# The first self attention's query weights, loaded as two contiguous halves with four query products behind each

**Profile.** The page is one execution under the profiler, slowest core; times in us unless marked ns, Lnnn a source line. Parts: engine busy times, 40 slices in busy tenths (PEclk is TensorE's granted clock), DMA queues, the critical chain, the costliest instruction groups (busy, mean ns, idle before and its releaser), DMA issues.

```text
span 202.7 us, 4100 instructions; the slowest of 8 cores (200.7 to 202.7 us)
## 1 busy us (share of the span) xinstructions
PE 185.9 (92%) x1690; PEld 151.9 (75%) x1690; DVE 113.8 (56%) x217; ACT 113.4 (56%) x190; POOL 60.2 (30%) x78
## 2 busy tenths in 40 slices
PE   0598979999999999999999999999999999998994
PEld 0585968768888878988887799688667677776793
DVE  4138866977865747573223235644897894760131
ACT  2026556668777777578798366442312547465522
POOL 6801047895314422422257154121400000000010
PEclk9999999999999999999999999999999999999999
DMA  5999990000000000000000000000000000000000
GB/s 86 292 316 323 229 301 21 6 0 0 2 0 3 0 0 0 3 0 0 0 0 5 0 0 0 3 0 0 3 2 0 3 3 0 3 3 3 3 0 13
DMA packets 3458, 8.25 MB, mean 41 GB/s; under 512 B 784, under 2 KB 1296, under 8 KB 3440
## 3 DMA queue, kind: packets, MB, share of 16 engines
q1 hardware_dynamic: 3296, 7.93, 13.8%
q10 hardware_dynamic: 144, 0.07, 0.1%
HBM read 7.92 MB, written 0.07 MB: 39 GB/s over the span
## 4 chain that ended last, share of the span: by engine, by line
PE 79%; DVE 10%; ACT 4%; DMA 3%; issue 2%; POOL 1%; SPq 0%; DVEq 0%; POOLq 0%
PE ps L1192 6%; PE ps L1063 5%; PE ps L609 5%; PE ps L616 5%; PE ps L667 5%; PE ps L610 5%; PE ps L669 5%; PE ps L668 4%; PE ps L674 4%; PE ps L528 3%; DMA sa_wq<-in_sa_wq 3%; PE ps L351 3%; PE ps L1263 3%; DVE pmax L548 3%; PE ps L1264 2%; PE ps L295 2%
## 5 line engine op out<-in xcount | busy, mean ns | idle before, releaser
L647 POOL TENSOR_TENSOR p_lo<-pT,p_hi 125x448 fp32r<-125x448 f32 x20 | 23.8, 1192 | 40.9 <-ACT p_hi L643 40.9
L624 ACT ACTIVATE pT<-ps 125x448 f32<-125x448 f32 x48 | 26.1, 544 | 13.6 <-PE ps L616 12.6
L636 ACT ACTIVATE pT<-ps 125x2016 f32<-125x2016 f32 (+1 forms) x11 | 18.7, 1699 | 17.5 <-PE ps L1192 17.5
L643 ACT CAST p_hi<-pT 125x448 fp32r<-125x448 f32 x48 | 27.2, 568 | 1.4
L555 DVE TENSOR_REDUCE pmax<-ps 128x1 f32<-128x500 f32 x30 | 19.9, 676 | 11.7 <-PE ps L528 11.6
L647 DVE TENSOR_TENSOR p_lo<-pT,p_hi 125x448 fp32r<-125x448 f32 x28 | 18.5, 659 | 12.3 <-ACT p_hi L643 11.9
L322 POOL TENSOR_TENSOR rstd<-var,neg_half 128x1 f32<-128x1 f32 x6 | 3.3, 557 | 73.8 <-DVE var L304 73.8
L1097 DVE TENSOR_REDUCE pmax<-ps 112x1 f32<-112x500 f32 x30 | 18.5, 672 | 4.7 <-PE ps L1063 4.6
L609 PE MATMUL ps<-q_lo,c_hi 96*125 96x448 f32 x48 | 18.2, 380 | 0.0
L667 PE MATMUL ps<-p_hi,cv_hi 125*97 125x448 f32 x48 | 17.8, 370 | 0.1
L616 PE MATMUL ps<-q_hi,c_hi 97*125 97x448 f32 x48 | 17.7, 369 | 0.0
(11 more groups left out here) (192 smaller groups left out, 364.8 us busy)
## 6 DMA issues: line engine op xcount, KB each, us to landing
ctxa<-in_ctx SPq DMA_DIRECT2D x2, 594.0 KB, 10.8
full<-in_full SPq DMA_DIRECT2D x1, 535.0 KB, 13.1
sa_wq<-in_sa_wq SPq DMA_DIRECT2D x1, 512.0 KB, 6.4
sa_wk<-in_sa_wk SPq DMA_DIRECT2D x1, 512.0 KB, 7.3
sa_wv<-in_sa_wv SPq DMA_DIRECT2D x1, 512.0 KB, 8.5
sa_wo<-in_sa_wo SPq DMA_DIRECT2D x1, 512.0 KB, 10.3
ca_wq<-in_ca_wq SPq DMA_DIRECT2D x1, 512.0 KB, 12.9
ca_wo<-in_ca_wo SPq DMA_DIRECT2D x1, 512.0 KB, 16.4
```

The costliest lines, as they stand in the source:

```text
L624: act.activation(pT[g % DEPTH], ps[0:KP, 2 + g % 3, 0:HS], ACT.Exp, scale=scale).then_inc(sem(n + ".p"), 1)
L643: act.copy(p_hi[g % DEPTH][:, :], pT[g % DEPTH][:, :]).then_inc(sem("ca0.ph"), 1)
L647: eng.tensor_tensor(p_lo[g % DEPTH][:, :], pT[g % DEPTH][:, :], p_hi[g % DEPTH][:, :].bitcast(F32), ALU.subtract).then_inc(sem("ca0" + sig ...
```

**Starting point.**

- time, median of 3 runs: 204.17 us (204.13 to 204.76)
- time of the profiled execution: 204.47 us
- its span, slowest core (core 6): 202.7 us
- spans of cores 0 to 7: 200.7, 201.2, 200.8, 201.1, 201.4, 200.7, 202.7, 200.9 us
- TensorE busy: 185.9 us, 92% of the span
- VectorE, ScalarE, GpSimd busy: 56%, 56%, 30%
- granted TensorE clock, all cores: 1.000
- sa_wq, issue to landing, core 6: 6.4 us
- sa_wk, sa_wv, issue to landing, core 6: 7.3 us, 8.5 us

**Reference program.**

```python
def _attention(xq, xkv, wq, wk, wv, wo, bo):        # 16 heads of 64
    q = (xq @ wq).reshape(B, S, N_HEADS, D_HEAD)    # wq: 128 x 1024
    k = (xkv @ wk).reshape(B, T, N_HEADS, D_HEAD)
    v = (xkv @ wv).reshape(B, T, N_HEADS, D_HEAD)
    attn = softmax(einsum('bihd,bjhd->bhij', q, k) * D_HEAD ** -0.5)
    return einsum('bhij,bjhd->bihd', attn, v).reshape(B, S, D_ATTN) @ wo + bo

h = _layernorm(x, ln1_g, ln1_b)
x = _attention(h, h, sa_wq, sa_wk, sa_wv, sa_wo, sa_bo) + x
h = _layernorm(x, ln2_g, ln2_b)
x = _attention(h, cond_emb, ca_wq, ca_wk, ca_wv, ca_wo, ca_bo) + x
... # feed-forward, then the second layer
```

**Modification.** The query weights lie in HBM as two contiguous blocks of 128 x 512 instead of one of 128 x 1024, and are loaded by two DMAs of 256 KB in place of one of 512 KB, each with its own semaphore. TensorE waits for the first block before query product 0 and for the second before query product 4. The tile sa_wq in SBUF, the products, their order and their signals stay as they were. The other loads follow in the same order, one issue later.

```diff
--- before.py
+++ after.py
@@ -258,7 +258,9 @@
 
         def load(sp):
             sp.dma_start(x_in[:, :], a["x"]).then_inc(sem("x_in"), 16)
-            sp.dma_start(sa_wq[:, :], a["sa_wq"]).then_inc(sem("sa_wq_in"), 16)
+            for j in range(2):
+                of = slice(j * 4 * D, (j + 1) * 4 * D)
+                sp.dma_start(sa_wq[:, of], a["sa_wq"][j]).then_inc(sem(("sa_wq_in", "sa_wq_rest")[j]), 16)
             sp.dma_start(sa_wk[:, :], a["sa_wk"]).then_inc(sem("sa_wk_in"), 16)
             sp.dma_start(sa_wv[:, :], a["sa_wv"]).then_inc(sem("sa_wv_in"), 16)
             sp.dma_start(mask_k[:, :, :], a["mask_k"]).then_inc(sem("mask_k_in"), 16)
@@ -348,6 +350,8 @@
             for bank, w, who in ((0, sa_wq, "q"), (2, sa_wk, "k")):
                 pe.wait_ge(*upto(f"sa_w{who}_in", 16))
                 for m in range(PAIRS):
+                    if who == "q" and m == 4:
+                        pe.wait_ge(*upto("sa_wq_rest", 16))
                     mm = pe.matmul(ps[:, bank + m // 4, (m % 4) * 128:(m % 4 + 1) * 128], w[:, m * 128:(m + 1) * 128],
                                    hT[:, :], start=True, stop=True)
                     if m % 4 == 3:
@@ -1765,7 +1769,7 @@
                                 for n, k in COLS], axis=1),
         "rows": np.stack([w(n) for n in ROWS]),
         "vb": w("L1_xattn_qkv_b")[2 * D:3 * D],
-        "sa_wq": w("L0_xattn_sa_wq"), "sa_wk": w("L0_xattn_sa_wk"), "sa_wv": w("L0_xattn_sa_wv"),
+        "sa_wq": np.stack(np.split(w("L0_xattn_sa_wq"), 2, axis=1)), "sa_wk": w("L0_xattn_sa_wk"), "sa_wv": w("L0_xattn_sa_wv"),
         "sa_wo": blocks(w("L0_xattn_sa_wo")),
         "ca_wq": w("L0_xattn_ca_wq"), "ca_wkT": blocks(w("L0_xattn_ca_wk").T),
         "ca_wv": np.pad(ca_wv, ((0, WPAD - ca_wv.shape[0]), (0, 0), (0, 0))),
```

**Forecast.** The slowest core, core 6, whose chain starts with the query-weight load, was taken to bound the kernel. An earlier product start takes 0.6 to 0.9 us off it, with two limits; predicted 203.5 us, 0.3% faster, range 202.8 to 204.3 us.

**Outcome.** Change in run time: -0.65%.

The changed kernel takes 203.18 us, against 204.23 us for the kernel before in the same comparison: a ratio of 0.9935, with a 95% interval of 0.9916 to 0.9954. One of its six runs, of 223.56 us, was in the slow state and counts in the median but not in the ratio, so that the medians differ by 1.05 us while the ratio stands for 1.3 us. The profiled execution took 203.28 us with a slowest span of 201.5 us.

What follows compares the result with a forecast made beforehand.

Steps and rivals of the forecast that it cites:

- What is won ahead of the products reaches the end nearly whole: Behind the query and key products: cores run alike, core 6 ending products 1.1 and 1.9 us later, spans 1.3 and 2.0 longer.
- TensorE stood 0.9 us for the weights alone on the slowest core: Before core 6's query products: hT ready at 6.69 us, weights landed at 7.56, TensorE idle about 0.9 us for them.
- The first half lands at 6.2 to 7.0 us, and products start at 6.8 to 7.1: Query-weight load on core 6: landing of the first 256 KB and resulting product start, estimated from the whole load's 6.4 us.
- The other cores become the bound 1.3 us below: Limit on the gain: other cores, at most 201.4 us, bound the time; some do not wait for query weights.
- a sum made on a single core: The forecast gain ahead of the products, summed on core 6: 0.6 to 0.9 us off that core.
- Part of an earlier start can go into more products at the slow pace: Limit in query and key products: core 0 starts 1.3 us before core 2, ends no earlier; 6.37 against 5.14 us.
- The second half may land as late as 8.6 us, and the keys' weights should be there: During query products: second half by 8.6 us causes no stand; key weights, issued 0.4 us later, ready for keys at about 10.4.
- The way to the slower side: Query-weight loads: second half lands later than the whole did, TensorE stands between halves, 204.9 us; slower by over 0.3%, chance 0.08.

**Why the prediction was right.**

The change makes the kernel 0.65% faster (ratio 0.9935, 0.9916 to 0.9954; medians 203.18 us in place of 204.23). The main cause: TensorE's first products waited for the whole load of the query weights on 6 of 8 cores, by 0.96 us on the slowest, and after the change 7 of 8 (6 of 8 when it was traced again) start as soon as the other operand, the transposed tokens hT, is there. That this wait is the cause, and that hardly more can be had from it, is shown by a kernel whose query products read a constant tile and wait for no query weights: it takes 203.07 us, 0.9939 (0.9923 to 0.9955) of the time before.

The mechanism was forecast rightly and the size at half: 0.3% was predicted. The steps that made the forecast too small were the landing of the first half and the bound that the other cores were to set.

- **"What is won ahead of the products reaches the end nearly whole": right.** In the traces of before and after, 188.4 to 188.7 us lay between the end of the query and key products and the end of the span, on every core. (In a second trace of the changed kernel it was 188.8 to 189.0 on four cores whose granted clock was 0.996 or 0.997.) With the first product held behind the key weights as well, the mean start moved from 6.74 to 8.75 us, the same 188.4 to 188.5 us followed, and the kernel took 205.85 us, 0.87% more.
- **"TensorE stood 0.9 us for the weights alone on the slowest core": right for that execution.** The slowest core's span fell by 1.2 us, from 202.7 to 201.5. Of the earlier start (7.70 to 6.25, 1.45 us), 0.96 us is this wait; the other 0.49 us is an hT that was ready earlier (6.69 against 6.20), since the tokens landed 2.6 instead of 3.1 us after issue. The change doesn't touch that load, and one core of the kernel without query weights had its tokens only after 3.2 us, so no gain is counted from it. The products themselves took 0.19 us more.
- **"The first half lands at 6.2 to 7.0 us, and products start at 6.8 to 7.1": the term that was mis-sized.** It was taken from the whole load's 6.4 us. The first half landed at 4.0 to 5.8 us, on one core 0.16 us after hT and on the others before it, so hT set the start: 5.70 to 6.30 us over the cores.
- **"The other cores become the bound 1.3 us below": missed.** This took one execution's late core for the kernel's. In 25 other runs of the kernel before, each of the eight cores was the slowest at least once, core 6 twice. The other cores waited too: cores 1, 2 and 4 stood 1.1 to 1.5 us for the weights before, started at 7.1 to 7.4 us and now start at 5.7 to 6.1. Before and after on one chip (15 and 6 runs), the mean core's span fell by 0.9 us, from 201.45 to 200.54, and that of the slowest of eight by 1.2 us, from 202.41 to 201.17. So most of the gain is one that all cores share, and the rest is that they lie closer together. That a sum made on a single core came within half of this is in part luck.
- **"Part of an earlier start can go into more products at the slow pace": not borne out.** The 32 instructions took 5.95 us in the mean before, 6.16 after and 5.96 when the changed kernel was traced again; started at 8.75 us they took 6.27, no less. The core pair that it was read from (6.37 us from 5.85, 5.14 us from 7.11) differed in when the faster pace came, and that varies from core to core, from 2.9 to 6.1 us after the first product over all traces.
- **"The second half may land as late as 8.6 us, and the keys' weights should be there": right for the second half, not always for the keys.** No core of the changed kernel stood between the halves in either of its traces; the latest second half landed at 7.8 us. But on one core of the second trace the key weights landed at 9.51 us and TensorE stood 0.3 us for them. The way to the slower side does exist: in a kernel that read the two halves as columns of the undivided matrix, one core's second half landed 7.57 us after issue, its TensorE stood until 9.24 us, and its span was 202.3 us.

What share each part of the change has, with the mean span of a core and that of the slowest of eight over the runs (us):

| kernel | ratio to before | mean core | slowest core |
|---|---|---|---|
| before, on two chips | | 201.4, 201.5 | 202.6, 202.4 |
| changed, in two comparisons | 0.9935, 0.9933 | 200.5, 200.5 | 201.2, 201.2 |
| two loads, one wait for both ahead of the first product | 0.9975 | 201.2 | 202.0 |
| two loads, two waits, halves read as columns of the undivided matrix, twice | 0.9961, 0.9957 | 200.7, 200.8 | 201.7, 201.5 |
| no wait for query weights | 0.9939 | 200.5 | 201.3 |
| first product behind the key weights too | 1.0087 | 203.2 | 204.2 |

With the two loads but one wait (0.9951 to 0.9999) about two fifths of the gain are left by the ratios and a quarter by the mean core, and the split wait brings the rest. The landings favour contiguous blocks clearly: 6 of 8 cores waited for the first strided half in both traces, 1 and 2 of 8 for the first contiguous one. Why two contiguous loads should bring all the weights a little sooner than one (in the three traces with one load the mean landing is 6.8 us, in the three with two contiguous loads the second lands at about 6.6) stays open, and at this size may be chance: the three means with one load alone run from 6.6 to 7.1.

The DMA page of the Trainium skill ("DMA: Bandwidth & Descriptors", Latency and other measured facts) reports copies between HBM tensors slowed when the row pitch is a large power of two (164 GB/s at 2 MiB, 103 at 4 MiB), and advises padding the pitch or laying tiles out contiguously. The runs here agree with the advice at a pitch of 4 KB: six cores waiting instead of one or two, and 0.2% of time. That the cause is the same is not shown.

**What to carry to other kernels.**

Look in each core's own chain for a load that the first products wait for whole; when they can start on a part, a core gains up to the next operand's arrival, and no more (here hT at 5.6 to 6.2 us). Count the wait on every core, not on the slowest of one execution, as the next execution can have another slowest core. If the time behind the products is the same on all cores, what is won at their end is won in full. Store the parts as contiguous blocks, and size the first so that the second lands while its products run: here 1.8 us of products behind the first half covered it.

**What the runs showed of the hardware.**

Where nothing holds the products up, TensorE's pace rises 2.9 to 6.1 us after the first one, at a moment that differs between cores: in the traces the instructions start every 0.21 us before it and every 0.11 us behind it. The windows of the query and key products (line 351) before the change (stretch, length, busy time and instructions of PE and PEld, granted clock, DMA share, GB/s), core 2 and then core 6:

```profile
8.70:9.70 1.00, 1.00 (x7) 1.00 (x6) 1.00 0.99 321
9.70:10.70 1.00, 1.00 (x10) 1.00 (x10) 1.00 1.04 323
```

```profile
11.70:12.70 1.00, 1.00 (x6) 1.00 (x6) 1.00 1.03 265
12.70:13.70 1.00, 1.00 (x10) 1.00 (x9) 1.00 0.96 347
```

Core 2, started at 7.11 us, is already at the fast pace in the stretch from 9.7 us; core 6, started at 7.70 us, only in that from 12.7 us. The granted clock reads 1.00, the level of 2.4 GHz, in all four rows, so it is the count of instructions that shows the step. Over all traces the 32 instructions took 5.1 to 6.7 us where nothing held them up between, a spread of 1.5 us between equal cores that is larger than the whole gain of the change. With the first product held back to 8.75 us in the mean, the rise moved with it, from 11.2 to 13.9 us. The Trainium skill ("TensorE: Matmul & The Clock Gate", Part 1) has the clock start at its lower level, 1.2 GHz, and double with sustained work, at a moment that varies by half a microsecond either way with where the first product falls. The traces agree on the two paces, by 0.21 and then 0.11 us. They differ on the spread, which is 3 us here. Why it is so wide no run shows.

The same load lands very differently from core to core: the undivided 512 KB took 4.6 to 6.4 us from issue to landing before the change, on cores running the same program; the core on which it took 6.4 was the slowest of that execution.
